# Cross attention by double steps, with row-maximum scores on 64-row halves of the array

**Trace summary.** One profiled execution on the slowest core, in us unless ns is written; L12 is line 12 of the kernel. 1 busy time (PEld: TensorE's weight loads), 2 busy tenths in 40 slices (PEclk: granted clock), 3 DMA queues, 4 the chain that ended last, 5 costly groups with the idle time before them and its releaser, 6 DMA issues. The chain is left out here.

```text
span 795.5 us, 15229 instructions; the slowest of 8 cores (787.3 to 795.5 us)
## 1 busy us (share of the span) xinstructions
PE 614.1 (77%) x6075; PEld 374.7 (47%) x6075; DVE 508.9 (64%) x934; ACT 463.8 (58%) x925; POOL 94.9 (12%) x222
## 2 busy tenths in 40 slices
PE   0688749999987977999988886348767767567997
PEld 0545415655574543555556352124444444344766
DVE  3256237678335436678813533999988999699244
ACT  0437316777844632876755464468775677765533
POOL 5004202800001200220000200100000000000010
PEclk9999959999969989999999998557876786779999
DMA  7133660310003173460000056000000000000000
GB/s 234 47 128 82 107 184 1 95 33 2 3 13 119 64 124 124 55 74 1 2 1 2 1 87 186 1 0 1 2 1 1 1 1 1 1 2 1 2 1 7
DMA packets 18072, 35.64 MB, mean 45 GB/s; under 512 B 2316, under 2 KB 13906, under 8 KB 16978
## 3 DMA queue, kind: packets, MB, share of 16 engines
q1 hardware_dynamic: 18002, 34.68, 18.2%
HBM read 26.34 MB, written 8.33 MB: 44 GB/s over the span
## 5 line engine op out<-in xcount | busy, mean ns | idle before, releaser
L1336 DVE TENSOR_REDUCE mpart<-ring 128x1 f32<-128x400 f32 (+2 forms) x352 | 166.8, 528 | 75.1 <-PE ring L1110 74.2
L1284 ACT ACTIVATE prob<-xa_ps 128x512 f32<-128x512 f32 (+1 forms) x256 | 144.2, 595 | 34.7 <-PE xa_ps L1179 33.1
L1110 PE MATMUL ring<-k_st,q_st 128*128 128x400 bf16 (+2 forms) x352 | 92.1, 330 | 16.4 <-ACT q_st L1263 10.2
L1179 PE MATMUL xa_ps<-q_st,k_st 128*128 128x256 bf16 (+1 forms) x512 | 94.8, 277 | 1.6 <-ACT prob L1284 0.7
L2011 ACT ACTIVATE prob<-xa_ps 128x512 f32<-128x512 f32 (+1 forms) x104 | 60.8, 606 | 30.4 <-PE xa_ps L1709 29.4
L1705 PE MATMUL xa_ps<-neg_id,un 128*128 128x128 bf16 (+1 forms) x416 | 49.8, 254 | 36.1 <-ACT prob L2011 36.1
L1928 ACT ACTIVATE un<-s_sb 128x1601 fp8e4<-128x1601 f32 x31 | 47.6, 1536 | 44.4 <-DVE s_sb L2265 44.4
L1190 PE MATMUL xa_ps<-prob,va 128*9 128x128 f32 (+1 forms) x1664 | 66.6, 274 | 0.0
L1263 ACT ACTIVATE q_st<-ring 64x512 bf16<-64x512 f32 x40 | 23.7, 592 | 69.4 <-PE ring L1133 56.8
L1705 PEld LDWEIGHTS xa_ps<-neg_id,un 128*128 128x128 fp8e4 (+1 forms) x416 | 33.7, 116 | 58.7 <-ACT prob L2011 42.3
L2256 DVE MAX8 mpart<-s_sb 128x8 f32<-128x1601 f32 x32 | 56.7, 1814 | 6.0 <-ACT s_sb L1938 6.0
(11 more groups left out here) (376 smaller groups left out, 941.4 us busy)
## 6 DMA issues: line engine op xcount, KB each, us to landing
k_st<-kc_dram SPq DMA_DIRECT2D x24, 300.2 KB, 9.7
table<-in_rope SPq DMA_DIRECT2D x3, 1601.0 KB, 10.4
kc_dram<-k SPq DMA_DIRECT2D x9, 300.0 KB, 5.0
ctx_t<-in_ctxT SPq DMA_DIRECT2D x3, 800.5 KB, 6.5
w<-in_w SPq DMA_DIRECT2D x1, 2048.0 KB, 12.1
w<-in_w SPq DMA_DIRECT2D x1, 1856.0 KB, 8.7
kc_dram<-k SPq DMA_DIRECT2D x9, 200.0 KB, 5.6
w<-in_w SPq DMA_DIRECT2D x1, 1664.0 KB, 9.3
```

Source lines behind the costliest of these rows:

```text
L1110: nc.tensor.matmul(ring_ps[:, r % BANKS, 0:w], p.q_st[:, hf, 2 * t + pl, qt * P:(qt + 1) * P], k_st[:, t, pl, c0:c0 + w], start=True, stop ...
L1179: last = nc.tensor.matmul(out, k_st[:, t, pl, keys], p.q_st[:, :, 2 * t + pl, qt * P:(qt + 1) * P], start=True, stop=True)
L1284: nc.scalar.activation(prob[0:size, s % NPROB, :], x_ps[0:size, s % XBANKS, :], ACT.Exp, scale=HEAD_SCALE).then_inc(g["exp"].sem, 1)
L1336: nc.vector.tensor_reduce(mpart[:, n % 4, row, c:c + 1], ring_ps[:, r % BANKS, 0:chunks[c][1]], AX.X, ALU.max).then_inc(g["red"].sem, 1)
```

**Old kernel.**

| what | before |
|---|---|
| time, median of 3 | 795.64 us (794.1 to 796.2) |
| profiled execution, its own time | 797.33 us |
| its span, slowest core (6) | 795.5 us (cores 787.3 to 795.5 us) |
| TensorE / VectorE / ScalarE / GpSimd busy | 614.1 / 508.9 / 463.8 / 94.9 us |
| ring reductions of VectorE, 352 | 166.8 us |
| exponentials of ScalarE, 256 | 144.2 us |
| mean granted TensorE clock, cores | 0.883 to 0.902 |

**Computes.**

```python
x = x + attn(ln(x)) @ w_so                       # self attention
q = (ln(x) @ w_q).reshape(B, L, 16, 8)           # layer 1: rope on q and k
k, v = project(context)                          # 1601 keys
s = einsum('bqhd,bkhd->bhqk', q, k) * 8 ** -0.5
x = x + einsum('bhqk,bkhd->bqhd', softmax(s), v) @ w_co
```

**Modification.** Three parts. First, in a cross attention the ring matmul of head half `hf` uses only the 64 rows of that half, for queries and keys, so that two neighbouring ring matmuls lie in different row halves of the array. Second, the order of the steps: two steps are done together, on TensorE as `x_scores` twice, all ring score items of both, the values that are due, then the other ring items; ScalarE as two exponentials and then its ring items. Third, in `Onward` VectorE splits both query halves, after it has normalised the second one; GpSimd splits none; and the closing `keep_warm` (18 or 14 matmuls of 512 columns) becomes 24 or 18 pairs of 64-row matmuls of 128 columns.

```diff
+def keep_warm_halves(p, banks, n):
+
+    for _ in range(n):
+        for hf in range(2):
+            rows = slice(HALF * hf, HALF * (hf + 1))
+            p.nc.tensor.matmul(banks[:, hf, 0:P], p.id_bf[rows, :], p.place[rows, 0, 0, 0, :], start=True, stop=True)
...
-        keep_warm(p, self.bank[:, 2, :], 18 if self.rope else 14)
+        keep_warm_halves(p, self.bank[:, 2:4, :], 24 if self.rope else 18)
...
-            elif k == self.PROJ and c == 0:
-                self.n_split = self.split(dve, nc.vector, s["dchain"], self.n_split, c, s["dparts"], table)
-
-    def pool(self, pool, table):
+                if c == 1:
+                    self.n_split = self.split(dve, nc.vector, s["dchain"], self.n_split, 0, s["dparts"], table)
+            elif k == self.PROJ and c == 1:
+                self.n_split = self.split(dve, nc.vector, s["dchain"], self.n_split, 1, s["dparts"], table)
...
-        done = 0
-        for c in range(1, NC):
-            done = self.split(pool, self.p.nc.gpsimd, self.s["pchain"], done, c, self.s["pparts"], table)
...
+        if cross and not beside:
+            for k in range(0, self.end, 2):
+                both = self.items[k] + self.items[k + 1]
+                self.items[k] = [item for item in both if item[0] == "s"]
+                self.items[k + 1] = [item for item in both if item[0] != "s"]
...
         if cross:
-            return s + 3 if j % 2 == 0 and j < NT - 1 else s + 2
+            before = s - j - 1
+            start = s // 2 * 2 + 2
+            return start if s < NT else max(start, av_step(before) + 2)
...
-                nc.tensor.matmul(ring_ps[:, r % BANKS, 0:w], p.q_st[:, hf, 2 * t + pl, qt * P:(qt + 1) * P], k_st[:, t, pl, c0:c0 + w],
+                rows = slice(HALF * hf, HALF * (hf + 1)) if cross else slice(0, P)
+                nc.tensor.matmul(ring_ps[:, r % BANKS, 0:w], p.q_st[rows, hf, 2 * t + pl, qt * P:(qt + 1) * P], k_st[rows, t, pl, c0:c0 + w],
...
+            if cross:
+                for k in range(0, END + TAIL, 2):
+                    for s in range(k, min(k + 2, END)):
+                        x_scores(s)
+                    for item in items.get(k, []):
+                        ring_item(item)
+                    for s in values_at.get(k, []):
+                        values(s)
+                    for item in items.get(k + 1, []):
+                        ring_item(item)
+                    for n in combine_at.get(k, []) + combine_at.get(k + 1, []):
+                        combine(*divmod(n, NG))
...
+                if cross:
+                    for s in range(k, min(k + 2, END)):
+                        expo(s)
+                    for n in ocopy_at.get(k, []):
+                        sums_out(n)
+                    for item in items.get(k, []) + items.get(k + 1, []):
+                        ring_out(item)
+                    continue
```

More of the change, by code:

```diff
@@ L703, in __init__ @@
         self.totals = dict(bmm=extra, bias=1, op=NC, res=NC, x=NC, mean=NC, xc=NC, sq=NC, var=NC, ln=NC, eps=1, rstd=NC, xn=NC, h=NC, proj=NC * self.per,
-                           f=NC * self.per, dchain=split, pchain=split, dparts=1, pparts=1, loaded=32 * NG)
+                           f=NC * self.per, dchain=2 * split, pchain=0, dparts=2, pparts=0, loaded=32 * NG)
     def waves(self, first, upto):
@@ L826, in dve, with pool @@
                 nc.vector.tensor_tensor(self.h[:, c, :], self.h[:, c, :], self.rstd[:, c, :], ALU.mult).then_inc(s["xn"].sem, 1)
-            elif k == self.PROJ and c == 0:
-                self.n_split = self.split(dve, nc.vector, s["dchain"], self.n_split, c, s["dparts"], table)
-    def pool(self, pool, table):
+                if c == 1:
+                    self.n_split = self.split(dve, nc.vector, s["dchain"], self.n_split, 0, s["dparts"], table)
+            elif k == self.PROJ and c == 1:
+                self.n_split = self.split(dve, nc.vector, s["dchain"], self.n_split, 1, s["dparts"], table)
+    def pool(self, pool):
         self.p.nc.gpsimd.memset(self.eps[:], EPS[self.layer]).then_inc(self.s["eps"].sem, 1)
-        done = 0
-        for c in range(1, NC):
-            done = self.split(pool, self.p.nc.gpsimd, self.s["pchain"], done, c, self.s["pparts"], table)
     def sp(self, sp, x_done, stores):
@@ L1207, in _ @@
                 ring_item(item)
[L1208 to L1219, removed]
+            if cross:
[10 more added lines that the diff above has]
+                        combine(*divmod(n, NG))
+            else:
+                for k in range(END + TAIL):
+                    mine = items.get(k, [])
+                    if k < END:
+                        x_scores(k)
+                    for item in mine[:2]:
+                        ring_item(item)
+                    for s in values_at.get(k, []):
+                        values(s)
+                    for item in mine[2:]:
+                        ring_item(item)
+                    for n in combine_at.get(k, []):
+                        combine(*divmod(n, NG))
             if onward:
@@ L1292, in _ @@
                 ring_out(item)
[L1293 to L1299, removed]
+            for k in range(0, END + TAIL, 2):
+                if cross:
[6 more added lines that the diff above has]
+                    continue
+                for k1 in (k, k + 1):
+                    if k1 < END:
+                        expo(k1)
+                    for n in ocopy_at.get(k1, []):
+                        sums_out(n)
+                    for item in items.get(k1, []):
+                        ring_out(item)
             if onward:
@@ L1312, in _ @@
             if onward:
-                onward.pool(pool, table)
+                onward.pool(pool)
             g["kcp"].passed(done["k"])
```

**Effect.** New time over old: 1.0092, so slower.

The change makes the kernel slower: 804.08 us (median of 5, 800.26 to 806.01) against 795.64 us; the ratio is 1.0092, 95% interval 1.0066 to 1.0119. The profiled execution took 806.01 us, its span on the slowest core (0) is 804.2 us. Here and in the experiments the ratios and intervals leave out runs in which one die ran slow at a lower clock, while the medians hold every run.

What follows compares the result with a forecast made beforehand. It took TensorE to set the pace in the steady part of a cross attention, with ScalarE and VectorE waiting for matmuls. 795.6 - 10 (two cross attentions) - 4 (layer 1's self attention end) = about 782 us, 8 in 10 between 771 and 794.

Steps and rivals of the forecast that it cites:

- The second term: End of layer 1's self attention: VectorE's split and short warming end 3 to 5 us sooner, counted as 4 us.
- the first: Two cross attentions: ring matmul pairs on two row halves win about 5 us each, 10 us for two.
- The matmuls ahead of the first step: Start of each cross attention: the first 8 or so of 64 pairs, bound by VectorE, left out of the gain.
- The price of the double steps: Cross attentions: about half of 9.5 us taken back for shape changes, second scores waiting for a bank, VectorE's 0.38 us spare.
- The gain of the row halves: Steady part of each cross attention: a pair costs 0.17 us less, 56 pairs could give 9.5 us.
- The end of self attention: Layer 1: split and warming end 3 to 5 us sooner, 4 us counted; nothing won in layers 0 and 2.
- The rival that the prediction named: Cross attentions: 64-row matmuls do not overlap, or shape changes cost 0.12 us per double step; 804 us; slower given 0.13.

**Why the prediction was wrong.**

It forecast 782 us, from 10 us won in the two cross attentions (layers 0 and 1) and 4 us at the end of layer 1's self attention. The kernel took 804.08 us. The second term came out, the first failed: by the parts, the cross attentions lost 10.1 us in place of winning 10 us. The main cause is two costs. Doing two steps together cost 7.5 us. The two stages reached their first maximum 4.7 us later, 4.2 us of it by the 64-row matmuls ahead of the first step, through a low TensorE clock. The 64-row pairs won only 2.1 us back.

- **The matmuls ahead of the first step were put at nothing, and that step failed.** In a cross attention, "ring" matmuls make the scores of which VectorE takes the row maximum, and some of them run ahead of the first step. The prediction left these out as bound by VectorE. Their pace is VectorE's, one every 0.48 us before and after, but in this kernel their shape decided TensorE's clock. With 64 rows the granted clock was 0.50 for more than 8 us in layer 1 on the slowest core, where it had been 1.00, and the eight warming matmuls and the first maximum behind them came late, by 2.50 us in layer 0 and 2.19 us in layer 1. With only these first matmuls put back on all 128 rows, the first maximum came at 14.04 and 14.02 us after the start of the stage, against 16.54 and 15.75 us (14.04 and 13.56 us in the kernel before): 4.2 of the 4.7 us came back, and the ratio to the kernel before fell from 1.0092 to 1.0036.
- **The price of the double steps was mis-sized.** The prediction saw that two score steps side by side leave the second one waiting for a bank, and took back about half of 9.5 us in each stage for that, the changes of array shape and VectorE's small reserve together. With the double steps alone, on full rows, the kernel took 807.07 us against 797.32 us for the kernel before beside it (ratio 1.011), 7.5 us in the two stages by the parts. The steady double step did not show it: 1.43 us, as before. It is lost where a projection or a turned maximum comes in: in one such place 3.14 us against 2.34 us for the same matmuls, as the second score step waits for ScalarE's copy of the maximum and nothing else is in between. With the ring matmuls put back between the two score steps, the ratio fell to 1.0046 and 5.8 us of the 7.5 us came back. What keeps the first units 1.3 and 1.6 us longer even then stays open: the projections at the end of a double step or the later values.
- **The gain of the row halves was right in size for a pair, and mostly eaten.** Two ring matmuls took 0.34 us and not 0.50 us, as the prediction had hoped. Each change of shape costs about 0.1 us. With the 64-row matmuls alone, in the old order, two steps take 1.48 us, longer than the 1.43 us before; behind two joined score steps they take 1.37 us. Over units 2 to 8 (a unit is 13 steps) the halves are worth 0.95 us in each stage (81.45 to 80.50 us and 80.19 to 79.23 us), of the 9.5 us that were counted before half was taken back.
- **The end of self attention was right.** It forecast 4 us in layer 1, from a split of the queries by VectorE alone and a shorter warming, and nothing in layers 0 and 2, where the key load ends last. The way to layer 1's cross attention shrank by 3.43 us, and that part of the change alone gave 794.18 us against 797.32 us (ratio 0.9947). The three waits for the key load stayed, 38.9 us before and 39.6 us after.
- **The rival that the prediction named had the right time by luck.** It put the time at 804 us from halves that do not overlap or from changes of shape of 0.12 us beyond what is saved. The halves overlap, and the changes are about 0.1 us, but in the double steps the pairs pay for them; the clock and the wait for ScalarE's copy of the maximum were not in it.

By the parts: +2.50 and +2.19 us at the starts, +2.04 and +2.33 us in the first units, +0.10 and +0.94 us in the later units, -3.43 us ahead of layer 1's stage, together +6.7 us; the ratio gives +7.3 us.

**What to carry to other kernels.**

A steady loop that gets shorter does not tell what the stage does: most of the loss sat in the first 35 us of each stage, the rest in later steps with odd work, so take times at a few fixed marks on all cores before and after. The matmuls that TensorE does while it waits for another engine can decide the clock of what comes next: here, packing them into half of the array cost 4.2 us, more than the 2.1 us that it saved in the loop. And two steps that wait for the same slower engine want other work between them: putting like next to like left a wait of 0.5 us here, five times the change of shape of 0.1 us that it spares.

**What the runs showed of the hardware.**

64-row matmuls at the pace of VectorE's reductions, one every 0.48 us, left the granted clock at 0.50 (1.2 GHz) for more than 8 us, and with the 64-row matmuls alone put into the kernel before they let it fall from 1.00 (2.4 GHz) to 0.63 and then 0.50. Full-row matmuls at the same pace raised it from 0.50 to 1.00 within 8 us with the run-ahead put back on full rows, and only in the fourth stretch of 4 us in layer 0 of the kernel before. Eight of these matmuls in a row come one by one in both shapes, so two running in the time of one does not account for it; what differs there is the rows in use, 64 or 128. Two 64-row matmuls on the two row halves, into two banks, took 0.34 us, as one does. Going from full-row to 64-row matmuls or back took about 0.1 us more than staying in one shape (0.32 against 0.23 us, 0.28 against 0.17 us).
